# A slot table built from rounded one-hot operands, one slot later

## What was changed

The one-hot rows and the columns become float32r. The score is split into a rounded high part and the rest, so the table has 108 columns instead of 72, and VectorE adds the two parts after reading them. The low part's columns are written in slot 25. The table and its reading move from slot 27 to slot 28. The array `past` moves to another place in memory.

```diff
...
 ROOT_SEED = 0x5f3759df
 ROOT_STEPS = 3
 ROOT_OPS = 2 + 4 * ROOT_STEPS
-TABLE_W = 2 * SLOT_TILES
+TABLE_W = 3 * SLOT_TILES
 
 CONSTS = [("ident", P), ("before", P), ("ones", P), ("halves", P), ("eye2", M), ("row_pair", 2), ("half_cols", 2),
           ("pick_rows", 4), ("sel_rows", 2), ("den_rows", H),
...
     with ExitStack() as shared_with_xnt:
 
         XGH, XGL = (sb(name, [P, UNR * D], F32R, shared_with_xnt) for name in ("XGH", "XGL"))
+    with ExitStack() as also_shared_with_xnt:
+
+        XNTR = sb("XNTR", [P, KD * T], F32R, also_shared_with_xnt)
     XNT = sb("XNT", [P, KD * T])
     ROUTED_W = 2 * UNR * D + 3 * UNR * F
     ATT_W = XNT[:, ROUTED_W:ROUTED_W + 4 * KD * D]
...
 
     TILES3 = SLOT_TILES // UNR
     FFN_PER = dict(stat=NT, mv=NT, seed=1 + 18, root=6 * ROOT_OPS, xn0=GT, xn=GT * (NG - 1), xt_ready=NG, xt_sb=KD * NG, lg_ready=NG // QG, lgt_sb=NG // QG, logits=NG // QG, mx=1, oh=1,
-                   act_small=2, xs_out=16 * NG, cnt_ready=3, rt=42, slots=1, rows_hot=NT // 4, cols_hot=2, table=1, who=3, expert_of=1, nobody=2,
+                   act_small=2, xs_out=16 * NG, cnt_ready=3, rt=44, slots=1, rows_hot=NT // 4, cols_hot=3, table=1, who=4, expert_of=1, nobody=2,
                    gu=KF * NG, silu=KF * NG, h=KF * NG, x_new=2 * NG, gath0=16 * TILES3, gath1=16 * TILES3,
                    gath2=16 * TILES3, xg_t=SLOT_TILES, xgt=SLOT_TILES, xgl=FULL_TILES, hh=KF * NG, hl=KF * NG, dn=KF * NG, whi=2 * FULL_TILES, wlo=2 * FULL_TILES,
                    xh0=KD, xl0=KD, xh=NG - 1, xl=NG - 1, rg=SLOT_TILES, ru=SLOT_TILES, rsilu=SLOT_TILES, rh=SLOT_TILES, ht_ready=SLOT_TILES,
...
     COUNT_SLOT = 16
     TURN_LAST_SLOT = 22
     ROUTING_SLOT = dict(choose=14, one_hot=15, count_first=16, count_rest=17, count_tiles=18, place_halves=19, slot_numbers=20, slot_places=21,
-                        tile_hot=22, owners=23, scores=24, find_experts=26, read_table=27)
-    TABLE_SLOT = 27
+                        tile_hot=22, owners=23, scores=24, scores_low=25, find_experts=26, read_table=28)
+    TABLE_SLOT = 28
     WARM = 8
     GATE_BANK, UP_BANK = (0, 5), (1, 6)
     NROUNDS = TILES3 - 1
...
         with ExitStack() as shared_with_wd:
 
             XHL = [sb(f"XHL{i}_{n}", [P, KD * GW], F32R, shared_with_wd) for i in range(4)]
+        with ExitStack() as also_shared_with_wd:
+
+            WDR = sb(f"WDR_{n}", [P, E * KF * D], F32R, also_shared_with_wd)
         B = dict(WD=b("WD", E * KF * D))
         B.update(WG=b("WG", E * KD * F), WU=b("WU", E * KD * F))
         with ExitStack() as shared_with_hb:
...
         B["SECOND"] = dict(WG=X[:, half_at:half_at + KD * F], WU=X[:, half_at + KD * F:half_at + 2 * KD * F], WD=B["HB"][:, 0:KF * D])
         assert half_at + 2 * KD * F <= NT * D
         B["XN"] = [B["WG"][:, i * GT * D:(i + 1) * GT * D] for i in (4, 5, 0, 1, 2, 3, 6, 7)]
-        at = E // 2 * KF * D
-        for name, cols in (("RT1", NT * E), ("RT2", ENTRIES * 2 * E), ("RT3", NT * E), ("STILEF", NT), ("SROWF", NT), ("TOKEN_SCORE", NT), ("ROW_NO", P)):
+        at = score_high = E // 2 * KF * D
+        for name, cols in (("STILEF", NT), ("SROWF", NT), ("TOKEN_SCORE", NT), ("SCORE_HIGH", NT), ("SCORE_LOW", NT), ("ROW_NO", P)):
             B[name] = B["WD"][:, at:at + cols]
+            score_high = at if name == "SCORE_HIGH" else score_high
             at += cols
+        for i, name in enumerate(("RT1", "RT2", "RT3")):
+            B[name] = B["WD"][:, at + i * NT * E:at + (i + 1) * NT * E]
+        B["PAST"] = B["XS"][:, 0:ENTRIES * 2 * E]
         B["LGT0"], B["LGT1"] = (B["WD"][:, at + i * GW:at + (i + 1) * GW] for i in range(2))
-        B["COLS"] = B["WD"][:, at:at + 2 * NT * SLOT_TILES]
-        assert at + 2 * NT * SLOT_TILES <= E * KF * D and at + 2 * GW <= E * KF * D - KD * GW
+        B["COLS"], B["ROUNDED_COLS"] = (w[:, at:at + 3 * NT * SLOT_TILES] for w in (B["WD"], WDR))
+        B["SCORE_HIGH"] = WDR[:, score_high:score_high + NT]
+        assert at + 3 * NT * SLOT_TILES <= E * KF * D and at + 2 * GW <= E * KF * D - KD * GW
         at = E * KF * D - KD * GW
         B["XT0"] = XNT[:].rearrange("p (k t) -> p k t", k=KD)[:, :, 0:GW] if n == 0 else \
             B["WD"][:, at:at + KD * GW].rearrange("p (k t) -> p k t", k=KD)
-        B["ROW_HOT"] = [XNT[:, t // (NT // KD) * T + t % (NT // KD) * P:][:, 0:P] for t in range(NT)]
+        B["ROW_HOT"] = [XNTR[:, t // (NT // KD) * T + t % (NT // KD) * P:][:, 0:P] for t in range(NT)]
         at = 2 * UNR * D
         for name, cols in (("RS", UNR * F), ("RH", UNR * F), ("HT", UNR * F)):
             B[name] = B["XNT"][:, at:at + cols]
...
                 dve.tensor_scalar(B["EXPERT"][0:1, ENTRIES:ENTRIES + 1], last, 16.0, 16.0, ALU.mult, ALU.add).then_inc(s["rt"], 1)
                 step[0] += 1
 
-            cols = B["COLS"].rearrange("p (v t c) -> p v t c", v=2, t=NT)
+            cols = B["COLS"].rearrange("p (v t c) -> p v t c", v=3, t=NT)
+            rounded_cols = B["ROUNDED_COLS"].rearrange("p (v t c) -> p v t c", v=3, t=NT)
 
             def tile_hot():
 
-                then(dve.tensor_tensor(cols[:, 1], B["STILEF"].unsqueeze(2).broadcast_to([P, NT, SLOT_TILES]),
+                then(dve.tensor_tensor(cols[:, 2], B["STILEF"].unsqueeze(2).broadcast_to([P, NT, SLOT_TILES]),
                                        const("tile_no").unsqueeze(1).broadcast_to([P, NT, SLOT_TILES]), ALU.is_equal))
 
             def owners():
-                dve.tensor_tensor(cols[:, 0], cols[:, 1], const("token_next").unsqueeze(2).broadcast_to([P, NT, SLOT_TILES]), ALU.mult).then_inc(s["cols_hot"], 1)
+                dve.tensor_tensor(rounded_cols[:, 0], cols[:, 2], const("token_next").unsqueeze(2).broadcast_to([P, NT, SLOT_TILES]), ALU.mult).then_inc(s["cols_hot"], 1)
 
             def scores():
                 need(dve, "act_small", 2 - n)
-                dve.tensor_tensor(cols[:, 1], cols[:, 1], B["TOKEN_SCORE"].unsqueeze(2).broadcast_to([P, NT, SLOT_TILES]), ALU.mult).then_inc(s["cols_hot"], 1)
+                then(dve.tensor_copy(B["SCORE_HIGH"], B["TOKEN_SCORE"]))
+                then(dve.tensor_tensor(B["SCORE_LOW"], B["TOKEN_SCORE"], B["SCORE_HIGH"].bitcast(F32), ALU.subtract))
+                dve.tensor_tensor(rounded_cols[:, 1], cols[:, 2], B["SCORE_HIGH"].bitcast(F32).unsqueeze(2).broadcast_to([P, NT, SLOT_TILES]),
+                                  ALU.mult).then_inc(s["cols_hot"], 1)
+
+            def scores_low():
+                dve.tensor_tensor(rounded_cols[:, 2], cols[:, 2], B["SCORE_LOW"].unsqueeze(2).broadcast_to([P, NT, SLOT_TILES]), ALU.mult).then_inc(s["cols_hot"], 1)
 
             def read_table():
 
                 need(dve, "table", 1)
-                owner, score_of = (banks[4][:, i * SLOT_TILES:(i + 1) * SLOT_TILES] for i in range(2))
+                owner, score_high, score_low = (banks[4][:, i * SLOT_TILES:(i + 1) * SLOT_TILES] for i in range(3))
                 dve.tensor_scalar(B["SCORES"][:], owner, 0.0, float(NOBODY + 1), ALU.is_equal, ALU.mult).then_inc(s["who"], 1)
                 need(dve, "who", 1)
                 dve.scalar_tensor_tensor(B["WHO"][:], owner, -1.0, B["SCORES"][:], ALU.add, ALU.add).then_inc(s["who"], 1)
                 need(dve, "who", 2)
-                dve.tensor_copy(B["SCORES"][:], score_of).then_inc(s["who"], 1)
+                dve.tensor_copy(B["SCORES"][:], score_high).then_inc(s["who"], 1)
+                need(dve, "who", 3)
+                dve.tensor_tensor(B["SCORES"][:], B["SCORES"][:], score_low, ALU.add).then_inc(s["who"], 1)
 
             def find_experts():
 
-                past = B["RT2"][:]
+                past = B["PAST"]
                 entry_ends = const("entry_ends").rearrange("p (t v) -> p t v", v=2)
                 then(dve.tensor_tensor(past.rearrange("p (t v e) -> p t v e", v=2, e=E), ends_and_odd.unsqueeze(1).broadcast_to([P, ENTRIES, 2, E]),
                                        entry_ends.unsqueeze(3).broadcast_to([P, ENTRIES, 2, E]), ALU.is_le))
...
                         owners()
                     elif slot == ROUTING_SLOT["scores"]:
                         scores()
+                    elif slot == ROUTING_SLOT["scores_low"]:
+                        scores_low()
                     elif slot == ROUTING_SLOT["find_experts"]:
                         find_experts()
                     elif slot == ROUTING_SLOT["read_table"]:
...
 
             def slot_table():
 
-                need(pe, "cols_hot", 2)
-                cols = B["COLS"].rearrange("p (v t c) -> p t v c", v=2, t=NT)
+                need(pe, "cols_hot", 3)
+                cols = B["ROUNDED_COLS"].rearrange("p (v t c) -> p t v c", v=3, t=NT)
                 for t in range(NT):
                     if t % 4 == 0:
                         need(pe, "rows_hot", t // 4 + 1)
-                    ins = pe.matmul(banks[4][:, 0:TABLE_W].rearrange("p (v c) -> p v c", v=2), B["ROW_HOT"][t], cols[:, t],
```

(1 more changed line is left out.)

## The computation

```python
x = x + 0.5 * ffn(layernorm(x))
x = x + attention(layernorm(x))
x = x + 0.5 * ffn(layernorm(x))

def ffn(x):                       # 4096 tokens of 256, F = 512, E = 8
    shared_out = swiglu(x, shared_gate, shared_up, shared_down)
    logits = x @ gate_w.T
    top_id = argmax(logits, axis=-1)
    score = sigmoid(max(logits, axis=-1))
    xs = x * score[:, None]
    for e in range(8):            # only an expert's own tokens are not zero
        acc += swiglu(where(top_id == e, xs, 0), r_gate[e], r_up[e], r_down[e])
    return shared_out + acc
```

## The kernel as it stood

| | before |
|---|---|
| median of three runs (lowest, highest) | 1117.53 us (1116.5, 1119.56) |
| the profiled execution: its time, its span | 1114.59 us, 1112.8 us |
| granted TensorE clock, mean | 0.995 |
| TensorE busy | 1070.7 us, 96% of the span |
| VectorE, ScalarE, GpSimd busy | 66%, 50%, 48% |
| share of TensorE on the chain that ended last | 76% |
| slot table products (L1934), both parts | 128 instructions, 14.5 us |

### Profiler output for the unedited kernel

One profiled execution on the slowest core, in us unless ns is written; L12 is line 12 of the kernel. 1 busy time (PEld: TensorE's weight loads), 2 busy tenths in 40 slices (PEclk: granted clock), 3 DMA queues, 4 the chain that ended last, 5 costly groups with the idle time before them and its releaser, 6 DMA issues.

```text
span 1112.8 us, 29681 instructions
## 1 busy us (share of the span) xinstructions
PE 1070.7 (96%) x11327; PEld 853.0 (77%) x11328; DVE 736.2 (66%) x1384; ACT 553.9 (50%) x920; POOL 533.2 (48%) x746
## 2 busy tenths in 40 slices
PE   8999999999999999999999999899999999999996
PEld 6788887888876677767777777768888887788864
DVE  5736756776664586878878878765347566767752
ACT  4344335666654455456456455343433255666641
POOL 5720554666665562452553541327201726766662
PEclk8999999999999999999999999999999999999999
DMA  7263035232224320000000000105241242322232
GB/s 266 76 261 156 19 122 179 70 125 68 74 67 157 89 76 3 2 4 3 3 4 3 3 3 3 41 2 212 92 170 39 76 157 76 128 74 70 67 110 79
DMA packets 41172, 89.77 MB, mean 81 GB/s; under 512 B 5844, under 2 KB 30551, under 8 KB 40032
## 3 DMA queue, kind: packets, MB, share of 16 engines
q1 hardware_dynamic: 30416, 62.68, 15.9%
q0 software_dynamic: 10368, 25.19, 7.3%
q10 hardware_dynamic: 272, 0.26, 0.1%
HBM read 65.04 MB, written 26.21 MB: 82 GB/s over the span
## 4 chain that ended last, share of the span: by engine, by line
PE 76%; DVE 13%; ACT 4%; issue 3%; DMA 2%; POOL 1%; ACTq 0%; DVEq 0%; POOLq 0%
PE PS L1996 15%; PE PS L1907 12%; PE PS L2010 10%; PE PS L1923 7%; PE PS L2003 3%; PE PS L2135 3%; PE PS L1838 2%; PE PS L2022 2%; PE PS L2255 2%; PE PS L2268 2%; PE PS L1941 2%; DVE A_NM L919 2%; ACT XNT L1412 1%; DVE A_NM L926 1%; PE PS L1934 1%
## 5 line engine op out<-in xcount | busy, mean ns | idle before, releaser
L1996 PE MATMUL PS<-WHL,XGH 128*128 128x512 f32 x528 | 182.3, 426 | 0.7 <-DVE WHL L780 0.6
L1741 POOL TENSOR_TENSOR A_W<-A_XC,CB 128x256 f32<-128x256 f32 x86 | 61.6, 736 | 150.1 <-DVE A_XC L1024 150.1
L2010 PE MATMUL PS<-WD,XNT 128*128 x528 | 126.7, 383 | 0.7 <-DVE HSB L839 0.7
L1308 ACT ACTIVATE XNT<-PS,SCORES 128x512 f32<-128x512 f32 x72 | 49.6, 689 | 140.6 <-PE PS L1996 117.0
L1647 POOL DMA_INDIRECT X<-xs_dram,WHO x72 | 91.3, 1269 | 55.2 <-issue 26.6
L1641 POOL TENSOR_SCALAR XNT<-WD 128x128 f32<-128x128 f32 x64 | 52.0, 831 | 129.3 <-DVE WD L656 129.3
L1996 PEld LDWEIGHTS PS<-WHL,XGH 128*128 128x128 f32 x528 | 94.1, 189 | 17.5 <-issue 1.5
L2010 PEld LDWEIGHTS PS<-WD,XNT 128*128 128x128 f32 x528 | 95.2, 190 | 13.9 <-issue 2.5
L1923 PE MATMUL PS<-SDH,HHL 128*128 128x256 f32 x512 | 103.5, 286 | 2.2 <-DVE X L710 2.0
L1996 PE MATMUL PS<-WHL,XGL 128*128 128x512 f32 x264 | 104.5, 396 | 0.0
L727 DVE TENSOR_TENSOR HHL<-HSB,HHL 128x512 fp32r<-128x512 f32 x64 | 45.7, 714 | 78.5 <-ACT HHL L1269 78.5
(11 more groups left out here) (308 smaller groups left out, 2622.4 us busy)
## 6 DMA issues: line engine op xcount, KB each, us to landing
xs_dram<-WG SPq DMA_DIRECT2D x16, 512.0 KB, 3.0
WU<-in_r_up SPq DMA_DIRECT2D x2, 4096.0 KB
shared_dram<-X SPq DMA_DIRECT2D x16, 512.0 KB, 3.1
WG<-in_r_gate SPq DMA_DIRECT2D x2, 4096.0 KB
WD<-in_r_down SPq DMA_DIRECT2D x4, 2048.0 KB
X<-in_x SPq DMA_DIRECT2D x7, 512.0 KB, 9.4
X<-mid_dram SPq DMA_DIRECT2D x7, 512.0 KB, 3.9
X<-in_r_gate SPq DMA_DIRECT2D x6, 512.0 KB
```

The source lines that it names most:

```text
L1308: act.activation(B["RS"][:, u * F:(u + 1) * F], banks[1 + u % 2][:], ACT.Silu, scale=B["SCORES"][:, bass.ds(t if tile is None else tile, 1 ...
L1741: pool.tensor_tensor(B["W"][:].rearrange("p (a m) -> p a m", m=M)[:, part, :], B["XC"][b % 2][:].rearrange("p (a w) -> p a w", w=XW)[:, pa ...
L1996: ins = pe.matmul(banks[bank][:], tok, w[:, k * F:(k + 1) * F], start=(k == 0 and i == 0), stop=(k == KD - 1 and i == 2))
L2010: ins = pe.matmul(banks[7][:, 0:D], B["HT"][:, u * F + f * P:u * F + (f + 1) * P], B["WD"][:, bass.ds(ex * (KF * D) + f * D, D)], start=(f ...
```

## Forecast, written ahead of the run

The prediction took TensorE, busy for 96% of the span, to bound the kernel. From 1117.5 us it took 7.0 for both tables and added 0.5 for VectorE, about 1111; it predicted 1110.8 us, range 1107 to 1114.5.

## Measured

Change in run time: -0.39%.

The kernel with the change takes 1111.45 us against 1115.11 us before (medians of 20 runs each). The ratio is 0.9961 with a 95% interval of 0.9949 to 0.9973, so 4.3 us less, from 3.0 to 5.7 (the medians alone differ by 3.7). One run on each side took about twice as long as the others, 2628.02 and 2226.99 us, and is not in the ratio. In a second comparison, of 5 runs against 17, the ratio was again 0.9961 (0.9946 to 0.9976).

The account below looks back on a forecast made before the run.

Parts of the forecast that it names:

- The path: TensorE, busy for 96% of the span, bounds the kernel; the slot table lies on the chain ending last in each feed-forward part.
- The table, 3.6 us instead of 7.1, and 7 us for both: Slot table's 32 products: one instruction each at 0.11 us, 3.5 us less per table; 108 columns cost nothing over 72.
- The case of a quicker load: Slot table: if rounded weights load at 0.06 us a product, a table takes 2 us and the gain is near 10.
- a pace like that of 256-column products: Slot table: at the 256-column products' pace, 1.64 us for 12, the gain is 3.3 to 3.5 us each.
- The one-hot rows: GpSimd's rows end at 150.2 and 883.1 us; the table one slot later ends at 152.5 and 885.5, 0.7 later than before.
- The slower case: GpSimd writes rounded rows a third slower, 8.6 us later; both tables wait, kernel about 1122 us; chance of slower 0.05.
- The added work of VectorE, 0.5 us in all: Slot 25: one 1.35 us product and three small operations of some 0.2 us fit narrowly before the gate product; 0.5 allowed.
- The sum: Whole kernel: 1117.5 - 7.0 + 0.5, about 1111 us; chance of faster 0.84, same 0.11, slower 0.05.

## Looking back

### Why the prediction was right, and where it was too high

The main cause is shown: with rounded operands each of the 64 products of the two tables is one TensorE instruction instead of two at the same pace of 0.11 us, and a table takes 3.51 us instead of 7.10. With plain f32 operands put back alone, a table took 7.13 us and the kernel ran at 0.9993 of the time before (0.9978 to 1.0008), where the changed one runs at 0.9961 (0.9949 to 0.9973). Of the 7.2 us that the tables give up, 1.6 us are lost again in a wait for VectorE, because the table is read one slot later and in four operations instead of three.

- *The path.* It was said that TensorE bounds the kernel where the table stands. Right: the table's 3.51 us lie on the chain that ended last, in both parts.
- *The table, 3.6 us instead of 7.1, and 7 us for both.* Right: 3.51 us, 7.2 us for both. The pace was read from narrow products in the attention as that of the weight load, so that 108 columns would cost what 72 did. The plain table with 108 columns took 7.13 us against 7.10 with 72. The Trainium skill, page "TensorE: Matmul & The Clock Gate", section "LDWEIGHTS (loading the stationary operand)", gives the load as the number of weight columns over 1.2 GHz, which makes an estimate of 107 ns for 128. The traces agree, with a pace of 3.51/32 = 110 ns. That the load sets the pace is the reading that fits; the runs show that the columns, from 72 to 108, do not. The case of a quicker load, 2 us a table, did not come. The other one, a pace like that of 256-column products, was summed wrong: 1.64 us for 12 is 0.137 us each, so 4.4 us a table and 2.7 less, not 3.3 to 3.5; it did not come either.
- *The one-hot rows.* It was said that they end at 150.2 and 883.1 us, just in time for a table one slot later. Right: they ended at 150.5 and 882.8 us, and TensorE waited for none. With the table back in slot 27 it waited 2.8 and 2.7 us, the clock fell to 1.2 GHz in or behind each table, and the kernel took 1.0058 of the time before. The slower case, given as about 1122 us, needed rows a third slower: ends 8.6 us later, near 158.8 and 891.7, are 6.3 and 6.2 us behind the ends of the tables, which gives about 1124. A tile took 859 ns instead of 831, 3% more, and rounding is not the reason, as it took 861 ns with plain operands. The median tile was 601 ns before, 599 ns after and 603 ns with plain operands, so the growth lies in a few long tiles; the changed kernels have one more large VectorE product, of 1.48 us, while GpSimd writes these tiles, but its effect on them was not run apart.
- *The added work of VectorE, 0.5 us in all.* This term was mis-sized, and put in the wrong place. The new operations of slots 24 and 25 made TensorE wait nowhere. What cost was the reading of the table, which the sum took as free: one slot later it stands ahead of the shared output that TensorE waits for, at a time when VectorE also splits the first routed weights. The wait there grew from 0.39 to 1.18 us in the first feed-forward part and from 0.14 to 0.93 us in the second, 1.6 us in all. Moving nothing but the slot in the kernel before gave 1.1 us of it; with the reading behind the shared output the wait was back at 0.40 and 0.13 us.
- *The sum.* 7.2 - 1.6 = 5.6 us, and the span at full clock fell by an estimated 5.7 us (1107.9 to 1102.2, each a mean with an error of 0.3 to 0.4, and for the most part not timed beside each other). The measured ratio is worth 4.3 us, with an interval that reaches to 5.7. The difference of 1.3 us was not traced to an instruction: the mean time lost to the clock was 0.6 us more after (6.6 against 6.0, errors of 0.3 to 0.4 each, so it may be chance), and the rest is within what the medians scatter. The forecast of 6.7 us less was 2.4 us too much for the measured ratio, of which the mis-sized term is 1.1 us. That the forecast time, 1110.8 us, lies so near the measured 1111.45 is in part luck: it was counted from 1117.53 us, the median of three runs, where the 20 runs of before had a median of 1115.11.

The profiled pair alone shows 2.9 us between the spans. The granted clock of its two traces says why that is too little. Of after, the stretches 615 to 635 and 920 to 932 us ran in part at half clock (0.91 and 0.86), where the kernel before had 1.00:

```profile
615.00:635.00 20.00, 18.24 (x354) 13.85 (x352) 16.34 (x25) 8.07 (x19) 10.59 (x13) 0.91 0.01 2
...
920.00:932.00 12.00, 10.08 (x43) 8.04 (x41) 5.95 (x9) 6.39 (x10) 7.34 (x8) 0.86 0.25 76
```

That is 20 x 0.09 + 12 x 0.14 = 3.5 us, of which the kernel before gave back 1.5 us by a colder start (0.89 instead of 0.94 over its first 30 us). The first of these stretches is over 240 us from either table, the second 36 us behind the second table. Falls in them come and go between executions: a second trace of the same changed kernel has none in either, and the kernel before with nothing but the slot moved, whose tables are as long as before, has one between 920 and 940 us (0.91). So they are not put down to the change.

### What to carry to other kernels

Where narrow products keep the same pace whatever their columns, count instructions and not columns: here an operand type that halved the instructions halved the time, and extra columns (a second part of the score, 108 instead of 72) were free. When a piece of work is moved by a slot, look at what else the other engines do in the new slot, and what the next wait of the bounding engine hangs on, the small reading of a result included. And read the granted clock beside the waits: a stage in which the bounding engine idles between small pieces can cost about as much in clock as in the waits themselves (5.0 us beside 5.5 in the profiled run with the table left in slot 27).

### What was not expected of the hardware

- With the table in slot 27, waits of 2.8 and 2.7 us inside the two short tables, none longer than 1.7 us, went with a fall of the granted clock to 0.53 and 0.52 in the stretches in and behind them. That cost 5.0 us in the profiled run, beside 5.5 us of waits.
- With the reading of the table put ahead of the split of the routed weights, VectorE showed 1.27 us of "issue" ahead of the split, whose input had been ready for 1.0 us. The program loads two register values at that place.
- GpSimd's one-hot tile took 831 ns in the kernel before, 859 ns in the changed one and 861 ns in the changed one with plain operands, while the median tile stayed at 599 to 603 ns: what grew was a few long tiles, and not by their type.
